# A four-layer convolution stack on 8 cores: layer 0's windows as shared 8x8 blocks instead of one overlapping window per patch

## The chip, the cores and the metric

One Trainium2 chip, 8 of its cores, each with one image of 32 channels, 128 x 128 pixels, fp32. The cores share nothing. The metric is the device time in microseconds (us) of the slowest core.

## The reference

Four layers on x (8, 32, 128, 128), each `x = x + layer(group_norm(x))`, the group norm being per channel. Only layer 0 matters here:

```python
q  = conv2d(conv2d(x, q_w, 0), q_dw, 1, groups=c)          # 1x1, then depthwise 3x3
kv = conv2d(conv2d(x, kv_w, 0), kv_dw, 3, groups=2 * c)    # 1x1 to 64, then depthwise 7x7
k, v = kv[:, :c], kv[:, c:]
out = ifft2(fft2(patchify(q, 8)) * fft2(patchify(k, 8))).real   # per 8x8 patch
out = (out - mu) / sqrt(var + 1e-5) * ln_w + ln_b          # over the channels
out = conv2d(out * v, proj_w, 0) + proj_b
```

Layers 1 to 3 are 3x3 convolutions with gelu, gates, batch norms and skips.

## The kernel before

An image is cut into 4 bands (`BLK`) of 32 rows, so a band's 32 channels fill 32 of the 128 partitions. A band has 4 x 16 patches of 8x8: two halves (`half`) of two patch rows, 16 columns each; over the four bands a half has 128 patches, 64 per row quarter (`NQP`).

**Windows.** For each patch column the normalized image is cut on ScalarE and VectorE (`cut_kv`, L842, L1128) into strips `kvs` 14 pixels wide, with 3 pixels of overlap on each side, so neighbouring strips hold the same pixels twice. A *window job* (L477) makes the 1x1 convolution and turns pixels onto partitions at once: the stationary operand is 8 x 14 = 112 (or 84) pixels of one strip, the moving one the 128 columns of `wkv`. Four such matmuls fill one of 4 PSUM banks, which ScalarE evicts (L817) into `kvt`. Q has its own strips `qs` (cut on POOL, L1407) and jobs of 100 pixels (L485). Every fp32 matmul is two instructions in the trace.

**Depthwise steps.** `patch_conv` (L518) applies the 7x7 depthwise convolution and the 8x8 Fourier transform as one matrix per channel: `tk` for K (made on the chip by `make_tk`, L454, copied by VectorE, L1169), `tv` for V (loaded; pixels only). A step does 4 channels of all 64 patches of each row: two pieces of window rows by K and V, 16 matmuls of 128 columns, then Q's four (L529). K and V go to the two column halves of the array. ScalarE evicts a step in five operations (L830, L835), VectorE multiplies K by Q (`product`, L1080), POOL scales V (`affine`, L1424). Banks alternate, so a step waits for the evictions of the one two before.

**Parts.** The work goes in four parts (half, cc), cc being a half of the channels, 4 steps each (`STEPS`). Part (1,1) alone already does 8 channels of half the patches per step (`nch > CG`), 32 matmuls of 64 columns. The order is written out by hand, the same on each engine:

- windows (0,0) with `make_tk` between its K/V and Q jobs, 4 steps; windows (0,1), 4 steps, with the lower half's strips cut between;
- windows (1,0); under them `inverse_early` (L536) and the layer norm of half 0 on VectorE (`center` L1090 and L1092, `variance` L1096, `scale` L1105), ScalarE (squares L847, roots L851) and POOL (`gate` L1432, `add_bias` L1437);
- `transposes` (L567), then 4 steps each with a `project` (L587) of half 0;
- 5 windows of (1,1), 2 steps, 3 windows, `inverse_late` for blocks 0 and 1, 2 steps, `inverse_late` for 2 and 3, and half 1's layer norm, transposes, projections, statistics (L1122) and the next group norm (POOL's root, L1384). POOL sets the pads of layer 1 (L1472 to L1478) behind the last transpose.

**DMAs.** All on SP's queue but one: image bands, constants, Q and K tables, V tables, late weights (for layers 1 to 3), then x again in rows, and behind the last step the late constants and the experts. `late` is a buffer of its own.

Of the kernel before, what the change touches and what calls it, by code (L numbers as in the profile page):

```python
# [6 lines left out]
ALU = mybir.AluOpType  # L7
# [27 lines left out]
PIECES = [(0, 8), (8, 16), (16, 24), (0, 8), (8, 14)]  # L35
HALF_PIECES = (0, 1, 2), (3, 4)
STRIP_TOP = -HALO, -HALO + PIECES[2][1]
STRIP_H = PIECES[2][1], PIECES[4][1]
MKV = [PATCH * WIN, (WIN - PATCH) * WIN]
# [6 lines left out]
JP = W // PATCH  # L46
NPAT = 2 * JP * BLK
# [4 lines left out]
STEPS = CC // CG  # L52
WJ = BANK // P
NWG = JP // WJ
NWP = WJ * BLK

WINDOW_BANKS = 4


def window_jobs(half, cc):  # L60
    kv = [(i, wg) for wg in range(NWG) for i in HALF_PIECES[half]]
    q = [(len(PIECES) + quarter, wg) for quarter in range(2) for wg in range(NWG)]
    return kv + q if cc == 0 else kv


JOBS, FIRST_JOB, N_JOBS = {}, {}, 0
for _part in ((0, 0), (0, 1), (1, 0), (1, 1)):
    JOBS[_part], FIRST_JOB[_part] = window_jobs(*_part), N_JOBS
    N_JOBS += len(JOBS[_part])
# [51 lines left out]
def build(nc, bands_in, rows_in, data_in, const_in, late_data_in, late_const_in, ktoep_in, qtoep_in, vtab_in, experts_in, out):  # L121
    ctx = ExitStack()
    with ctx:
# [8 lines left out]
        late = sb("late", N_LATE_DATA)  # L132
# [5 lines left out]
        xs = sb("xs", (GR + HALO) * W)  # L138
# [4 lines left out]
        KVS, QS = JP * STRIP_H[0] * WIN, JP * QHALF_H * WINQ  # L143
        SLOTS = len(PIECES) + 1
        KVT = SLOTS * C * NQP
        LAYER0, ARENA = columns([("spec", CN), ("vpix", CN // 2), ("qt", CN), ("kvs", KVS), ("qs", QS),
# [6 lines left out]
        LATE = ARENA - N_LATE_CONST  # L153
# [10 lines left out]
        def d(name):  # L164
            if name in LATE_DATA:
                return late[:, LATE_DATA[name][0]:LATE_DATA[name][0] + LATE_DATA[name][1]]
            return data[:, DATA[name][0]:DATA[name][0] + DATA[name][1]]
# [46 lines left out]
        xs_top = region(LAYER0["vb"][0], HALO * W)  # L214
        x_top = xs_top.rearrange("p (y w) -> p y w", w=W)
# [5 lines left out]
        kvs = layer0("kvs").rearrange("p (j y x) -> p j y x", j=JP, x=WIN)  # L221
        qs = layer0("qs").rearrange("p (j y x) -> p j y x", j=JP, x=WINQ)
        kvt = layer0("kvt").rearrange("p (s v c n) -> p s v c n", s=SLOTS, v=2, c=CC)
        vb = layer0("vb").rearrange("p (n c) -> p n c", c=C)

        zb = [spec_n[:, NB * b:NB * (b + 1), :] for b in range(LB)]
# [4 lines left out]
        def by_pixel(bank):  # L231
# [3 lines left out]
        zv = ring_b  # L235
# [26 lines left out]
        strip_pad, kvs_act, kvs_top, kvs_dve, kvs_edge, qs_pool, qs_edge = (  # L262
            sem(n) for n in ("strip_pad", "kvs_act", "kvs_top", "kvs_dve", "kvs_edge", "qs_pool", "qs_edge"))
        win_full, win_ev = sem("win_full"), sem("win_ev")
        kv_full, q_full, k_first, k_ev, spec_ready, v_ev = (
# [47 lines left out]

        def half_of_last(v, h):

            at = BANK * (CH - 1) + BANK // 2 * h
            return v[:, at:at + BANK // 2]
# [8 lines left out]
        def slot(i, cc):  # L326

            return i if i < 2 else 2 + cc if i == 2 else i + 1

        def window(half, cc, n):  # L330

            i, wg = JOBS[half, cc][n]
            bank = ps[:, (FIRST_JOB[half, cc] + n) % WINDOW_BANKS, :]
            if i < len(PIECES):
                m = (PIECES[i][1] - PIECES[i][0]) * WIN
                return (kvt[0:m, slot(i, cc), :, :, NWP * wg:NWP * (wg + 1)],
                        bank[0:m].rearrange("p (v c n) -> p v c n", v=2, c=CC))
            return (qt[0:MQ, :, i - len(PIECES), NWP * wg:NWP * (wg + 1)],
                    bank[0:MQ].rearrange("p (c n) -> p c n", c=C))

        def step_part(half, cc, step):


            if (half, cc) == (1, 1):
                return CC * cc + 2 * CG * (step % 2), 2 * CG, slice(NQP // 2 * (step // 2), NQP // 2 * (step // 2 + 1))
            return CC * cc + CG * step, CG, slice(0, NQP)

        def step_number(half, cc, step):
            return STEPS * (2 * half + cc) + step

        def strip_parts(buf, top, j0, j1, y0, y1):


            win = buf.shape[3]
            o = (win - PATCH) // 2
            row = top + y0
            src = x_top[:, row + HALO:row + HALO + y1 - y0, :] if row < 0 else x_raw[:, row:row + y1 - y0, :]
            parts = []
            for a, b in ((max(j0, 0), min(j1, 1)), (max(j0, 1), min(j1, JP - 1)), (max(j0, JP - 1), min(j1, JP))):
                if a < b:  # L360
                    first = o if a == 0 else 0
                    width = win - first - (o if b == JP else 0)
                    x0 = PATCH * a - o + first
                    span = src[:, :, x0:x0 + PATCH * (b - a - 1) + width]
                    if b - a == 1:
                        parts.append((buf[:, a, y0:y1, first:first + width], span))
                    else:
                        parts.append((buf[:, a:b, y0:y1, :], sliding(span, b - a, PATCH, width)))
            return parts

        def x_bank(half, b):

            return xq.rearrange("p (g q) w -> p g q w", g=BLK)[:, :, HR * half // BLK:HR * (half + 1) // BLK, PATCH * JB * b:PATCH * JB * (b + 1)]

# [5 lines left out]
        def _(sp):  # L380

            for (n0, n1), land in zip(RAW_PARTS, raw_land):
                sp.dma_start(xs[:, BANK * n0:BANK * n1], bands_in[:, HALO * W + BANK * n0:HALO * W + BANK * n1]).then_inc(land, 16)
            sp.dma_start(const[:, :], const_in).then_inc(const_land, 16)
            sp.dma_start(xs_top, bands_in[:, 0:HALO * W]).then_inc(raw_above, 16)
# [5 lines left out]
            sp.dma_start(xs[:, GR * W:], bands_in[:, (HALO + GR) * W:]).then_inc(raw_below, 16)  # L391
# [23 lines left out]
        def _(pe):  # L415
# [42 lines left out]
            def window_job(half, cc, n):  # L458


                i, wg = JOBS[half, cc][n]
                job = FIRST_JOB[half, cc] + n
                if (half, cc) == (1, 1) and n < WINDOW_BANKS:

                    pe.wait_ge(x0_add, n + 1)
                elif job >= WINDOW_BANKS:
                    pe.wait_ge(win_ev, job - WINDOW_BANKS + 1)
                if i < len(PIECES):
                    if cc == 0:

                        pe.wait_ge(kvs_edge, half + 1)
                        if half == 0:
                            pe.wait_ge(*((kvs_act, 1), (kvs_act, 2), (kvs_dve, 1), (kvs_act, 3))[wg])
# [1231 lines left out]
```

## Time and profile before

| | |
|---|---|
| median of 3 runs | 344.5 us (343.79 to 344.74) |
| the profiled execution | 345.15 us, span of its slowest core 343.1 us |
| spans of the cores | 339.7 to 343.1 us |
| TensorE busy | 317.4 us, 93% |
| VectorE, ScalarE, POOL busy | 226.7, 158.2, 125.0 us |
| moved by DMA | 14.57 MB |

Times in the rows are counted from the start of the span of one profiled execution. "PE" is TensorE's matmuls, "PEld" its weight loads, "DVE" VectorE, "ACT" ScalarE, "POOL" GpSimd. Busy times of pipelined matmuls overlap, so from start to start is the better measure of their pace.

### The profile page before, as it was taken

How to read it: one execution, taken by the hardware profiler on the slowest of the kernel's cores; microseconds unless marked ns; L12 is line 12 of the kernel's file. 1: busy time of each engine (PE TensorE's matmuls, PEld its weight loads, DVE VectorE, ACT ScalarE, POOL GpSimd, SP SyncE). 2: the span in 40 equal slices, each digit the busy share in tenths (PEclk: the TensorE clock that was granted, in tenths of full speed). 3: DMA queues.
4: the chain of work that ended last, by engine and by line, in shares of the span. 5: the costliest groups of instructions: out<-in, count | busy, mean ns of one | idle time of the engine just before them, and what ended most of it. 6: DMA issues, size and time to landing. Idle time of an engine off the chain costs nothing.

```text
span 343.1 us, 8444 instructions; the slowest of 8 cores (339.7 to 343.1 us)
## 1 busy us (share of the span) xinstructions
PE 317.4 (93%) x3638; PEld 199.8 (58%) x3638; DVE 226.7 (66%) x432; ACT 158.2 (46%) x279; POOL 125.0 (36%) x162
## 2 busy tenths in 40 slices
PE   8499999988989997799999999997999599999995
PEld 3399999975968985467774433333433133433343
DVE  3731625078988558968623926999899899871455
ACT  1345279697759677359233042200765400386200
POOL 1340255035403336869320014330833386473100
PEclk9879999999999999989999999999999899999999
DMA  7998000007000005100000000000000000000033
GB/s 191 312 268 221 2 2 4 0 2 246 1 2 2 4 2 138 26 1 4 2 4 0 2 0 2 1 2 0 2 2 0 2 0 3 0 2 2 2 122 124
DMA packets 3270, 14.57 MB, mean 42 GB/s; under 512 B 382, under 2 KB 894, under 8 KB 2590
## 3 DMA queue, kind: packets, MB, share of 16 engines
q1 hardware_dynamic: 3186, 13.91, 13.8%
q8 instruction: 29, 0.48, 0.6%
q0 software_dynamic: 48, 0.13, 0.1%
q14 instruction: 7, 0.06, 0.1%
HBM read 11.94 MB, written 2.10 MB: 41 GB/s over the span
## 4 chain that ended last, share of the span: by engine, by line
PE 59%; DVE 24%; ACT 7%; issue 4%; DMA 3%; POOL 2%; SPq 1%; DVEq 0%; POOLq 0%
PE ps L598 24%; PE ps L477 8%; PE ps L611 6%; PE ps L518 5%; ACT arena L830 4%; DMA arena<-q_toeplitz 3%; DVE arena L1302 3%; DVE arena L1054 3%; PE ps L708 2%; DVE arena L1105 2%; PE ps L485 2%; PE ps L454 2%; PE ps L440 2%; DVE arena L1270 2%; DVE arena L1264 1%
## 5 line engine op out<-in xcount | busy, mean ns | idle before, releaser
L598 PE MATMUL ps<-arena,late 128*32 128x512 f32 (+3 forms) x840 | 84.7, 560 | 0.1
L598 PEld LDWEIGHTS ps<-arena,late 128*32 128x32 f32 x840 | 31.0, 109 | 52.3 <-issue 48.6
L1080 DVE TENSOR_TENSOR arena<-ps,arena 64x256 f32<-64x256 f32 x64 | 27.1, 423 | 28.2 <-ACT arena L830 27.7
L1400 POOL COPY arena<-arena 64x512 f32<-64x512 f32 x32 | 27.3, 855 | 47.3 <-DVE arena L1309 15.8
L598 PE MATMUL ps<-arena,l3w 128*32 128x512 f32 (+3 forms) x432 | 41.7, 546 | 0.2 <-DVE arena L1054 0.2
L817 ACT ACTIVATE arena<-ps 112x512 f32<-112x512 f32 (+2 forms) x56 | 31.9, 595 | 19.3 <-PE ps L477 9.8
L812 ACT ACTIVATE arena<-xs,small 128x512 f32<-128x512 f32 (+2 forms) x27 | 18.1, 755 | 43.3 <-DVE small L1044 43.3
L477 PE MATMUL ps<-data,arena 128*112 128x128 f32 (+1 forms) x320 | 36.3, 274 | 0.2 <-DVE arena L1143 0.2
L477 PEld LDWEIGHTS ps<-data,arena 128*112 128x112 f32 (+1 forms) x320 | 35.2, 172 | 1.7 <-issue 1.6
L518 PE MATMUL ps<-arena,tk 112*64 112x128 f32 (+3 forms) x320 | 31.6, 253 | 2.0 <-ACT arena L835 1.9
L598 PEld LDWEIGHTS ps<-arena,l3w 128*32 128x32 f32 x432 | 17.9, 108 | 24.4 <-issue 23.2
L830 ACT ACTIVATE arena<-ps 32x512 f32<-32x512 f32 (+1 forms) x48 | 28.2, 588 | 8.3 <-PE ps L518 7.3
L518 PE MATMUL ps<-arena,tv 112*64 112x128 f32 (+3 forms) x320 | 31.7, 253 | 0.0
L518 PEld LDWEIGHTS ps<-arena,tk 112*64 112x64 f32 (+1 forms) x320 | 28.7, 136 | 4.6 <-issue 2.3
L1424 POOL TENSOR_TENSOR arena<-arena,data 128x256 f32<-128x256 f32 x16 | 11.7, 730 | 49.1 <-ACT arena L835 49.1
L518 PEld LDWEIGHTS ps<-arena,tv 112*64 112x64 f32 (+1 forms) x320 | 28.7, 136 | 0.0
L1059 DVE COPY arena<-arena 64x512 f32<-64x512 f32 x32 | 14.3, 446 | 19.1 <-ACT arena L977 11.7
L1395 POOL TENSOR_SCALAR arena<-xs,small 64x512 f32<-64x512 f32 (+2 forms) x27 | 22.8, 853 | 0.9 <-DVE small L1044 0.9
L1054 DVE TENSOR_SCALAR arena<-xs,small 64x512 f32<-64x512 f32 (+2 forms) x27 | 21.4, 863 | 0.1
L611 PE MATMUL ps<-arena,late 128*32 128x192 f32 (+4 forms) x432 | 20.5, 352 | 0.2 <-DVE arena L1054 0.2
L419 PE MATMUL ps<-tk 128*128 128x512 f32 x30 | 17.8, 726 | 1.5 <-DVE tk L1145 1.5
L611 PEld LDWEIGHTS ps<-arena,late 128*32 128x32 f32 x432 | 15.9, 111 | 5.4 <-issue 1.0
(131 smaller groups left out, 484.8 us busy)
## 6 DMA issues: line engine op xcount, KB each, us to landing
xs<-x_rows SPq DMA_DIRECT2D x1, 2048.0 KB, 8.2
arena<-k_toeplitz SPq DMA_DIRECT2D x1, 1568.0 KB, 17.1
xs<-x_bands SPq DMA_DIRECT2D x3, 512.0 KB, 6.1
out<-xs SPq DMA_DIRECT2D x3, 512.0 KB, 3.5
late<-late_weights SPq DMA_DIRECT2D x1, 1376.0 KB, 26.0
tv<-v_table SPq DMA_DIRECT2D x1, 896.0 KB
arena<-experts SPq DMA_DIRECT2D x1, 720.0 KB, 7.2
tv<-v_table SPq DMA_DIRECT2D x1, 672.0 KB
```

Of the source, the lines that this page charges most:

```text
L419: nc.tensor.matmul(ps[:, bank, :], rows[:, 0:P], rows[:, 0:BANK], start=True, stop=True)
L477: last = nc.tensor.matmul(ps[0:m, job % WINDOW_BANKS, :].rearrange("p (c j g) -> p c j g", j=WJ, g=BLK)[:, :, j, :], kvs[:, WJ * wg + j, y ...
L518: last = nc.tensor.matmul(ps[NF * v:NF * (v + 1), b, c:BANK:nch], t[0:MKV[h], h, ch0 + c, :], kvt[0:MKV[h], s0:s1 + 1:s1 - s0, v, ch0 - CC ...
L598: last = nc.tensor.matmul(ps[C * r:C * (r + 1), n if bank is None else bank, W * q.start:W * q.stop], w[:, r, dx, :], buf[:, q0 + q.start: ...
L611: last = nc.tensor.matmul(ps[C * r:C * (r + 1), n, to0:to1], w[:, r, dx, :], eighths(buf[:, q0 + q.start:q0 + q.stop, x0:x0 + W])[:, :, :, ...
L812: nc.scalar.activation(nin[0][:, q0:q1, LEFT:LEFT + W], xq[:, q0:q1, :], ACT.Identity, bias=nmr, scale=rstd).then_inc(nin_a, 1)
L817: nc.scalar.activation(to, bank, ACT.Copy).then_inc(win_ev, 1)
L830: last = nc.scalar.activation(spec[to:to + p1 - p0, :, sub, ch0:ch0 + nch], bank[p0:p1], ACT.Copy)
L1054: nc.vector.tensor_scalar(nin[1][64:P, q0 + 1:q1 + 1, LEFT:LEFT + W], xq[64:P, q0:q1, :], rstd[64:P, :], nmr[64:P, :], ALU.mult, ALU.add). ...
L1080: last = nc.vector.tensor_tensor(part, bank[NF * s:NF * (s + 1)], part, ALU.mult)
L1395: nc.gpsimd.tensor_scalar(nin[1][0:64, q0:q1, LEFT:LEFT + W], xq[0:64, q0:q1, :], rstd[0:64, :], nmr[0:64, :], ALU.mult, ALU.add).then_inc ...
L1400: nc.gpsimd.tensor_copy(inner(hid[1], n, 0, 0, 64), inner(hid[0], n, 0, 0, 64)).then_inc(hid_l, 1)
```

## The change

Layer 0 keeps the normalized image as plain 8x8 blocks `xn` (5 block rows, 18 block columns, the block grid shifted by the halo of 3), without overlap. A K/V window job now makes the 1x1 results of four pairs of neighbouring blocks: 128 pixels on the partitions. Even patches (`e` = 0 in `kvt`) need exactly such a pair per piece. Odd patches need the right block of one pair and the left block of the next: two DMAs per piece copy them within SBUF (`odd_windows`), partitions 64 to 127 onto 0 to 63 and the reverse, each 64 partitions of 1152 floats. A *side* job makes the one pair that lies behind the last even patch. `MKV` becomes 128 for both pieces, so K and V tables grow.

All steps do 8 channels (`NCH`) of the even or the odd patches. Half 1 does the even patches of both channel halves first, then the odd ones (`STEP_ORDER`). Window jobs of the next part go between the steps of half 0 (`BETWEEN`); all others run under half 0's layer norm. `make_tk` comes behind all windows of (0,0). Layer norm blocks hold even or odd patches alone, transposes take from both. POOL makes the lower two block rows. The late weights are loaded behind the last step, into the end of the arena.

```diff
+N_PIECES = GR // PATCH + 1
+MKV = [2 * PATCH * PATCH] * 2
+NCH = 2 * CG
+NM = JP // 2
+NEO = NM * BLK
+NE = NEO + BLK
+SLOTS = 6
+PARTS = (0, 0), (0, 1), (1, 0), (1, 1)
+NEW_PIECES = (1, 2, 0), (3, 4)
 def window_jobs(half, cc):
+    kv = [(KV, i, mg) for mg in range(2) for i in NEW_PIECES[half]]
+    kv.insert(len(NEW_PIECES[half]), (SIDE, NEW_PIECES[half], None))
+    return kv + [(Q, row, wg) for wg in range(NQP // NWP) for row in range(2)] if cc == 0 else kv
...
+STEP_ORDER = [(0, cc, step) for cc in range(2) for step in range(STEPS)]
+STEP_ORDER += [(1, cc, 2 * odd + step) for odd in range(2) for cc in range(2) for step in range(2)]
+def spread(first, end, n):
+    return [(first + (end - first) * i // n, first + (end - first) * (i + 1) // n) for i in range(n)]
+BETWEEN = spread(FIRST_JOB[0, 1], END_JOB[0, 1], STEPS) + spread(FIRST_JOB[1, 0], FIRST_JOB[1, 0] + N_KV[1, 0], STEPS)
...
         @block.sync
-            sp.dma_start(late[:, :], late_data_in).then_inc(late_land, 16)
-            sp.wait_ge(kvs_dve, 2)
-            sp.wait_ge(qs_pool, 2)
-            sp.wait_ge(kvs_act, 5)
+            def odd_windows(part):
+                for i in NEW_PIECES[part[0]]:
+                    even, odd = (kvt_flat[:, slot(i, part[1]), e] for e in range(2))
+                    sp.wait_ge(win_ev, piece_jobs(part, i))
+                    sp.dma_start(odd[0:NF], even[NF:P]).then_inc(odd_land[part], 16)
+                    sp.dma_start(odd[NF:P, 0:C * NE - BLK], even[0:NF, BLK:]).then_inc(odd_land[part], 16)
+            odd_windows((0, 0))
+            odd_windows((0, 1))
+            sp.wait_ge(xn_dve, 2)
+            sp.wait_ge(xn_act, 1)
+            sp.wait_ge(qs_edge, 2)
             sp.dma_start(xs[:, 0:PIX], rows_in).then_inc(x_land, 16)
+            odd_windows((1, 0))
+            odd_windows((1, 1))
             sp.wait_ge(kv_full, 4 * STEPS)
+            sp.dma_start(region(LATE + N_LATE_CONST, N_LATE_DATA), late_data_in).then_inc(late_land, 16)
...
         @block.tensor
             def window_job(n):
+                (half, cc), (kind, i, group) = JOBS[n]
+                if kind == KV:
+                    for m in range(WJ):
+                        at = P * (WJ * group + m)
+                        last = nc.tensor.matmul(bank.rearrange("p (c j g) -> p c j g", j=WJ, g=BLK)[:, :, m, :],
+                                                xn_flat[:, i, at:at + P], wkv[:, cc], start=True, stop=True)
+                elif kind == SIDE:
+                    for at, piece in enumerate(sorted(i)):
+                        last = nc.tensor.matmul(bank[:, P * at:P * (at + 1)], xn_flat[:, piece, P * NM:P * (NM + 1)], wkv[:, cc],
+                                                start=True, stop=True)
...
             def patch_conv(n):
+                if odd:
+                    pe.wait_ge(odd_land[part], 32 * len(NEW_PIECES[half]))
+                    if half == 1:
+                        pe.wait_ge(odd_land[0, cc], 32 * len(NEW_PIECES[0]))
+                else:
+                    pe.wait_ge(win_ev, FIRST_JOB[part] + N_KV[part])
+                for c in range(NCH):
+                    for h in range(2):
+                        for v, t in ((0, tkv), (1, tvv)):
+                            last = nc.tensor.matmul(ps[NF * v:NF * (v + 1), b, c:BANK:NCH], t[:, h, ch0 + c, :],
+                                                    kvt[:, slot_pair(half, cc, h), odd, v, ch0 - CC * cc + c, 0:NEO],
+                                                    start=h == 0, stop=h == 1)
...
             def transposes(half, b):
                 if half == 0:
-                    pe.wait_ge(z_dve, b + 1)
+                    pe.wait_ge(z_dve, 2 * (b // 2) + 2)
...
-                elif b < LB - 1:
-                    pe.wait_ge(z_pool, b + 1)
                 else:
-                    pe.wait_ge(z_dve, LB + 1)
+                    pe.wait_ge(z_pool, LB - 1)
+                    if b >= 2:
+                        pe.wait_ge(z_dve, LB + 1)
...
-            for n in range(len(JOBS[0, 0])):
-                if n == NWG * len(HALF_PIECES[0]):
-                    make_tk()
-                window_job(0, 0, n)
+            windows(0, END_JOB[0, 0])
+            make_tk()
...
+            for n in range(2 * STEPS):
+                patch_conv(n)
+                windows(*BETWEEN[n])
+            windows(BETWEEN[-1][1], BETWEEN[-1][1] + 1)
+            inverse_early()
+            windows(BETWEEN[-1][1] + 1, N_JOBS)
             for b in range(LB):
                 transposes(0, b)
+            for b in range(LB):
+                patch_conv(2 * STEPS + b)
+                project(0, b)
+            patch_conv(3 * STEPS)
             for b in range(2):
                 inverse_late(b)
+            for n in range(3 * STEPS + 1, 4 * STEPS):
+                patch_conv(n)
...
         @block.scalar
+            normalize_blocks(side_blocks(0, 3))
+            normalize_blocks([inner_blocks(2)])
+            windows(0, END_JOB[0, 0])
+            for n in range(2 * STEPS):
+                patch_conv(n)
+                windows(*BETWEEN[n])
...
+            patch_conv(3 * STEPS)
             for b in range(2):
                 squares(1, b)
+            patch_conv(3 * STEPS + 1)
             for b in range(2):
                 deviations(1, b)
+            patch_conv(3 * STEPS + 2)
+            patch_conv(3 * STEPS + 3)
             for b in range(2, LB):
+                squares(1, b)
+            for b in range(2, LB):
+                deviations(1, b)
+            for b in range(LB):
                 transposed(1, b)
...
         @block.vector
+            product(3 * STEPS)
             for b in range(2):
                 center(1, b)
+            product(3 * STEPS + 1)
             for b in range(2):
                 variance(1, b)
+            product(3 * STEPS + 2)
             scale(1, 0)
+            product(3 * STEPS + 3)
             scale(1, 1)
...
         @block.gpsimd
             cut_q(0)
+            pool.wait_ge(raw_below, 16)
+            lower_pieces()
             pool.wait_ge(bn_step, 1)
```

## Rows read from the trace of the kernel before

**Rows 1.** The stages: us from:to, busy us (instructions) by engine, granted clock, DMA share, GB/s.

```profile
...
8.60:15.00 6.40, 1.92 (x7) 0.79 (x5) 4.07 (x12) 0.68 (x2) 0.98 (x3) 0.93 0.98 290
15.00:21.60 6.60, 6.57 (x34) 6.57 (x35) 3.98 (x7) 3.87 (x5) 5.89 (x6) 0.55 1.02 334
46.00:80.50 34.50, 32.26 (x441) 30.75 (x440) 16.09 (x35) 29.13 (x55) 14.66 (x18) 1.00 0.10 28
80.50:99.90 19.40, 16.98 (x133) 13.73 (x132) 17.05 (x27) 13.22 (x28) 6.55 (x6) 1.00 0.16 63
146.90:150.20 3.30, 3.30 (x65) 2.92 (x65) 1.18 (x2) 2.17 (x4) 3.25 (x14) 0.54 0.00 0
...
```

**Rows 2.** The chain that ended last, in order of time: start, us, what.

```profile
...
21.62 10.48 PE ps L477 x96
32.10 6.99 PE ps L454 x64
...
46.07 1.92 PE ps L518 x32
...
81.41 1.10 PE ps L536 x4
...
99.91 0.66 PE ps L567 x4
...
102.47 0.44 PE ps L529 x8
102.91 1.01 PE ps L587 x32
...
118.55 2.02 PE ps L518 x64
120.56 0.47 PE ps L529 x16
...
136.39 1.94 PE ps L536 x8
...
152.28 0.56 POOL small L1384
...
195.88 1.53 PE ps L723 x12
...
```

**Rows 3.** The timeline of ScalarE: start, us, engine, line, operation.

```profile
...
55.88 1.80 ACT L830 ACTIVATE arena<-ps 64x512 f32<-64x512 f32 x3
57.70 0.77 ACT L835 ACTIVATE arena<-ps 64x256 f32<-64x256 f32 x2
58.50 2.55 ACT L817 ACTIVATE arena<-ps 112x512 f32<-112x512 f32 x5
...
71.03 1.28 ACT L842 ACTIVATE arena<-xs,small 128x154 f32<-128x154 f32 x2
...
```

**Rows 4.** The timelines of POOL, VectorE and TensorE near layer 0's end.

```profile
...
143.64 1.26 POOL L1437 TENSOR_TENSOR arena<-arena 128x512 f32<-128x512 f32 x1 [0.63 <-DVE arena L1105]
...
149.14 1.51 POOL L1478 MEMSET arena<- 128x1632 f32 x1
...
145.48 0.69 DVE L1108 TENSOR_TENSOR arena<-arena 128x512 f32<-128x512 f32 x1
...
150.20 0.70 DVE L1122 BATCH_NORM_STATS2 small<-ps 128x6 f32<-128x512 f32 x1 [1.01 <-PE ps L587]
...
146.81 3.34 PE L587 MATMUL ps<-arena,data 128*32 128x128 f32 x64
...
```

**Rows 5.** The groups by form, VectorE: count, busy us, mean ns.

```profile
...
L1090 DVE TENSOR_REDUCE small<-ps 128x16 f32<-128x512 f32 x8 | 5.5, 686 | 2.5 <-PE ps L536 2.5
...
```

**Rows 6.** DMA issues: size of one in KB, median us from issue to landing.

```profile
...
late<-late_weights SPq DMA_DIRECT2D x1, 1376.0 KB, 26.0
...
arena<-experts SPq DMA_DIRECT2D x1, 720.0 KB, 7.2
...
arena<-late_constants SPq DMA_DIRECT2D x1, 609.5 KB, 4.5
...
```

More of the change, by code:

```diff
@@ L46 @@
 JP = W // PATCH
+NJB = JP + 2
 NPAT = 2 * JP * BLK
@@ L341, in step_part @@
[L341 to L346, printed above, removed]
-        def step_number(half, cc, step):
[L349 to L357, printed above, removed]
-            parts = []
[L359 to L368, printed above, removed]
@@ new lines, in q_strips @@
+        def q_strips(half):
+            o = KQ // 2
+            src = x_raw[:, HR * half + HALO - o:HR * half + HALO - o + QHALF_H, :]
+            parts = []
+            for a, b in ((0, 1), (1, JP - 1), (JP - 1, JP)):
+                first = o if a == 0 else 0
+                width = WINQ - first - (o if b == JP else 0)
+                x0 = PATCH * a - o + first
+                span = src[:, :, x0:x0 + PATCH * (b - a - 1) + width]
+                if b - a == 1:
+                    parts.append((qs[:, a, :, first:first + width], span))
+                else:
+                    parts.append((qs[:, a:b, :, :], sliding(span, b - a, PATCH, width)))
@@ L456, in make_tk, with xn_ready @@
                     last.then_inc(tk_full, 1)
[L458 to L473, printed above, removed]
-                    y0, y1 = PIECES[i]
-                    m = (y1 - y0) * WIN
-                    for j in range(WJ):
-                        last = nc.tensor.matmul(
-                            ps[0:m, job % WINDOW_BANKS, :].rearrange("p (c j g) -> p c j g", j=WJ, g=BLK)[:, :, j, :],
-                            kvs[:, WJ * wg + j, y0:y1, :].rearrange("p y x -> p (y x)"), wkv[:, cc], start=True, stop=True)
+            def xn_ready(i):
+                if i < 3:
+                    pe.wait_ge(xn_act, 2 if i == 2 else 1)
+                    if i < 2:
+                        pe.wait_ge(xn_dve, 2 - i)
+                else:
+                    pe.wait_ge(xn_pool, 1)
@@ L488, in window_job @@
-                last.then_inc(win_full, 1)
-            def windows(half, cc):
-                for n in range(len(JOBS[half, cc])):
-                    window_job(half, cc, n)
-            def patch_conv(half, cc, step):
-                end = FIRST_JOB[half, cc] + len(JOBS[half, cc])
-                n = step_number(half, cc, step)
-                ch0, nch, sub = step_part(half, cc, step)
-                b = 4 + step % 2 * 2
+                    y0 = PATCH * patch_row(half, i)
+                    for m in range(WJ):
+                        j = 2 * (WJ * (group % 2) + m) + group // 2
+                        last = nc.tensor.matmul(bank[0:MQ].rearrange("p (c j g) -> p c j g", j=WJ, g=BLK)[:, :, m, :],
+                                                qs[:, j, y0:y0 + WINQ, :].rearrange("p y x -> p (y x)"), wq, start=True, stop=True)
@@ L500, in patch_conv, with windows @@
+                last.then_inc(win_full, 1)
+            def windows(first, end):
+                for n in range(first, end):
+                    window_job(n)
+            def patch_conv(n):
+                half, cc, step = STEP_ORDER[n]
+                part = half, cc
+                ch0, sub = step_part(cc, step)
+                odd = step // 2
+                b = 4 + n % 2 * 2
                 if n >= 2:
@@ L827, in patch_conv, with windows @@
+            def windows(first, end):
+                for n in range(first, end):
+                    window_job(n)
+            def patch_conv(n):
+                half, cc, step = STEP_ORDER[n]
+                ch0, sub = step_part(cc, step)
+                bank = ps[:, 4 + n % 2 * 2, :].rearrange("p (q n c) -> p q n c", c=NCH, q=2)
                 act.wait_ge(kv_full, n + 1)
                 for p0, p1, to in ((0, NF, 0), (NRE, NF, NF), (0, NRE, NF + NRE)):
-                    last = nc.scalar.activation(spec[to:to + p1 - p0, :, sub, ch0:ch0 + nch], bank[p0:p1], ACT.Copy)
+                    last = nc.scalar.activation(spec[to:to + p1 - p0, :, sub, ch0:ch0 + NCH], bank[p0:p1], ACT.Copy)
```

396 lines of the change are left out of this document (174 added, 222 removed).

## The prediction

> **What bounds the kernel now.** I read the busy time by stage first [rows 1], then the chain that ended last [rows 2], then the ScalarE, tail and operation rows [rows 3 to 5] and the DMA issues [rows 6]. Layer 0 fills the span up to the normalization of layer 1, whose reciprocal root starts at 152.28 [rows 2]; the change touches nothing behind that but where the late weights lie. So the question is by how much 152.28 moves. The reader should see that the limit changes five times on the way:
>
> - 21.6 to 46.1: TensorE alone. Windows of part (0,0) 10.48 us for 96 instructions (two per matmul), K tables 6.99 for 64, Q windows another 64, then the first depthwise step at 46.07 [rows 2]. That is 0.109 us per instruction with 128 moving columns, at full clock.
> - 46 to 81.4: TensorE and ScalarE by turns, 32.3 and 29.1 us busy of 34.5 [rows 1]. A step costs TensorE 1.92 + 0.47 but ScalarE 1.80 + 0.77, some 2.62 from step to step [rows 2, 3]; it then idles while windows run alone.
> - 81.4 to 99.9: VectorE's layer norm, 17 of 19.4 us busy [rows 1]. The half-1 windows lie under it.
> - 100.5 to 136.4: steps of half 1 with projections, 1.92 + 0.44 + 1.01 per step, then windows of part (1,1) alone on TensorE, then steps with ScalarE and the layer norm alternating.
> - 136.4 to 152.3: a chain of POOL and VectorE [rows 4], then transposes and projections at half clock, 0.54 [rows 1].
>
> **What the depthwise steps cost.** All sixteen steps become the form that part (1,1) has already: 8 channels, half of the patches. That form is in the trace: 64 instructions of 64 columns in 2.02 us against 32 of 128 columns in 1.92, and 0.47 for Q [rows 2]. I take 1.95 + 0.47 = 2.42, so 192 additional matmuls are free within 0.1 us a step. The larger contraction (128 rows for 112 and 84) adds no columns.
>
> **What the windows cost.** K/V windows go from 160 matmuls to 90: instructions 96, 96, 64, 64 become 54, 54, 36, 36. The stationary operand grows from 112 to 128 columns, and so it does for the K tables (64 instructions, number unchanged). Lower bound of one is 0.109 as now; the only row with 128 stationary and 128 moving columns is the 12 instructions in 1.53 us, 0.1275 each [rows 2], the first of which still pays for the switch. I take the middle, 0.118. The Trainium skill (TensorE: Matmul & The Clock Gate, section "LDWEIGHTS (loading the stationary operand)") has a load take its columns over 1.2 in ns, an estimated 107 for 128 columns, hidden under the moving operand; by it 0.109 would stand and the gain below would be 1.9 us larger. This is rival A.
>
> **Stage by stage, after.**
> 1. Windows (0,0): 54 x 0.118 = 6.4; Q 64 x 0.109 = 7.0; tables 64 x 0.118 = 7.6. The tables now come last, so the first step also waits for VectorE's last table copy, 0.9 (0.2 to start, 0.69 long; before it was under the Q windows). 21.6 + 21.8 = **43.4** for 46.1 (bounds 42.3 and 44.5). The batch norm constants slide behind the copies and delay the first product by about 1 us, which the second step covers.
>  The normalizations before 21.6 shrink (960 elements a piece without overlap); both engines have 4 us of slack there. POOL gets two lower pieces, some 4 us from about 19, needed 40 us later.
> 2. Steps 0 to 7. TensorE per step 2.42 plus windows of the next part: 1, 2, side + 1, 2 jobs, then 1, 1, side, 2 (a job 8 instructions 0.94, side jobs 0.71 and 0.47): 3.4, 4.3, 4.1, 4.3, 3.4, 3.4, 2.9, 4.3 = 30.0 (29.2 to 30.8). ScalarE's sum is 8 x 2.62 + 10 evictions of 0.5 to 0.6 (five in 2.55 [rows 3]) + 5 side evictions of 128 elements (0.28 each, from 0.59 for 512 and 0.385 for 256) = 28: now under TensorE. The cuts of kvs there (1.28 [rows 3] and one more) are gone. One stall: step 4 needs the last window of (0,1) evicted, and ScalarE serves step 3 first: 1.95 + 2.62 + 1.10 = 5.7 from step 3's start for TensorE's 4.3, so 1.4. The first inverse needs step 7's product: steps start at 43.4, 46.8, 51.1, 55.1, 60.8, 64.2, 67.6, 70.5; step 7 full 72.4, first three evictions done 74.5, product 75.4; TensorE is free at 75.7 after one Q job. **75.7** for 81.41 [rows 2], 5.7 earlier.
> 3. Layer norm of half 0: the same VectorE chain, 18.5 us. Under it lie 7 Q and 5 window jobs, 10.4 us of TensorE for 15 before. Two transposes instead of one now follow the last layer norm block (0.6 more). Step 8 starts at **95.4** for 100.5: 5.1 earlier.
> 4. Steps 8 to 11 with projections: 3.43 each, 13.7; step 12 ends 111.5 and two inverses run. VectorE centres both blocks 113.8 to 116.6 (0.69 an operation, 0.60 overlapped [rows 5]) behind product 12. ScalarE: squares to 117.2, evictions 13 to 119.8; product 13 and two variances, deviations to 121.4; evictions 14 and 15 to 126.65, first three of 15 at 125.85; last product **126.7** for 136.35: 9.6 earlier. The part (1,1) windows that ran alone here (64 instructions, 7 us) are gone, and ScalarE is the limit.
> 5. Tail. POOL and VectorE chain as before, moved by 9.6: third bias 144.9 becomes 135.3, fourth 146.1 becomes 136.5 [rows 4]. But a transpose now takes even and odd patches, so even the first waits for the third bias. Before, two of four transposes and projections lay under the chain. Now all four follow 135.3. TensorE has been idle since 129.7 by then, and the trace shows what follows that: 1.92 of 6.4 us busy before 15.0, then a granted clock of 0.55 [rows 1]. At 1.2 GHz: transpose 0.85, x 0.86, transpose 0.85, two projections 1.67 each (3.34 for two [rows 4]); then, at full clock, two transposes 1.4, two projections 2.1: 144.7. Statistics 0.8, then 1.3 to the reciprocal root; POOL's pads end at 146.4, 3.8 behind the last transpose. **146.9** for 152.28. The tail costs 4.3 more than before.
>
> Sum: 2.6 + 3.1 - 0.6 + 4.5 - 4.3 = 5.3 us. All low clock in the tail gives 4.2, all high 8.0. Window bounds: 208 instructions before the first inverse, by 0.009 more or less: 1.9 more to 2.0 less.
>
> The Trainium skill (same page, section "The HAM clock gate (the 'warmup' mystery)") says that the throttled state is the default and activity releases it; the half clock at 15 us and at 147 us [rows 1] agrees. Were there no such gate, the tail would be 2.7 shorter.
>
> **DMAs and queues.** Twenty copies of 288 KB within SBUF are added on SP's queue. Part (0,0) is issued at about 24 to 28 behind the tables (1 MB more there, 1.4 MB of late weights less), needed at 51.1. The nearest rows are the late constants and the experts, issued 0.4 us apart: 1330 KB landed in 7.6 us [rows 6]. At that rate six take 10 us: landed by 43. Part (0,1): last pair issued at about 61.3, 3.3 us, needed at 67.6. Half 1's have over 15 us. Each waits on SP alone; queued behind them is only the x load, which now goes out at about 62, 15 us sooner, and is wanted at 94. The late weights go behind step 15 (121.9): 2.7 MB with their followers, 14 us at the same rate, wanted at 147. Even the 26.0 us of the old issue, queued behind all tables [rows 6], would cost 1 us.
>
> **Time.** The profiled execution took 345.15 with a span of 343.1. 5.3 less gives 337.8 and 339.85; the median shown, 344.5, is 0.65 lower, so 339.2.
>
> **Rivals.** No change that can be told is within 0.3%, 1 us.
> - Forecast, gain 3.5 to 7: 339.2 (337.5 to 341). Chance 0.50.
> - A. Weight load hidden, or the clock back early in the tail: 5.3 + 1.9 = 7.2, 337.3; both, 10, 334.5. For it: loads of 112 columns hide fully now. Chance 0.22 beyond 7.
> - B. Windows at 0.1275 and the tail all at 1.2 GHz: 5.3 - 2.0 - 1.1 = 2.2, 342.3. For it: the one row at 0.1275, the 0.54. Chance 0.14 between 1 and 3.5.
> - C. Change without effect: layer norm and tail take back everything; the tail would have to cost 9.6 more, not 4.3. Only with all four projections as slow as 2.7 us. Chance 0.07.
> - D. Slower: the copies within SBUF of part (0,0) land late and step 2 waits. Its place is step 2 at 51.1, from there the delay goes through to the end. It decides when they land after 56.4: 1.7 MB in the 23 us from 33, 74 KB a us. The old late weights moved 1376 KB in 26.0, 53 a us [rows 6]; at that the copies land at 65.5, 14 us late, and the kernel takes 353. Against it: that issue was mostly queueing. Chance 0.07.
>
> Faster 0.86, same 0.07, slower 0.07. Range 334.5 to 342.7, leaving out C, D and the edges of A and B.
>
> **What would show it.** Steps of 64 instructions at 1.9 to 2.0 everywhere; windows 6.4 us for 54; step 0 at 43.4; first inverse at 75.7; no wait on the copies at steps 2 and 6; last product 126.7; TensorE idle over 5 us, then a low clock with four projections behind the third bias; reciprocal root at 146.9. It is wrong if a step waits for a copy, if the layer norm stretches when x lands and copies run beside it, or if window instructions pass 0.13.

## The result, and the profile after

The change makes the kernel slower. Over ten runs each the median is 348.3 us after and 345.0 before, ratio 1.007 with a 95% interval of 1.0044 to 1.0097; 339.2 was forecast. In some executions cores are held at a lower clock and take longer, whatever the kernel (on the chip of e1 to e4 cores 0 to 3 in all of them, on that of e5 to e8 one or more pairs in most): such executions are left out of the ratios, such cores out of the last column of the table of experiments, and the medians of e1 to e8 stand beside that of the kernel before on the same chip alone. The profiled execution took 347.48 us with a span of 345.2. Behind the reciprocal root of layer 1 nothing moved, so the question is again when it starts: 155.50 in the slowest core, 152.28 before.

The chain that ended last, of that core (start, us, what). L541 are K/V windows, L516 K tables, L579 and L589 K/V and Q of a step, L597 inverses, L628 transposes, L641 x, L870 and L877 evictions of windows; in the experiments the same lines stand one to three further down.

```profile
20.15 2.68 PE ps L541 x24
...
33.16 7.15 PE ps L516 x64
40.31 0.83 issue
41.14 2.09 PE ps L579 x64
...
66.60 2.02 PE ps L579 x64
68.73 4.39 issue
73.13 0.91 PE ps L589 x8
...
75.19 3.61 PE ps L579 x64
...
82.51 3.58 PE ps L597 x16
...
102.91 1.10 PE ps L628 x8
104.01 2.01 PE ps L579 x64
...
143.45 1.27 POOL arena L1477
144.76 1.12 PE ps L628 x4
145.88 1.71 PE ps L641 x2
```

These lines answer to [rows 2]: a window instruction takes 2.68 / 24 = 0.112 us, a depthwise step (L579) the 2.02 of before, step 0 starts at 41.14 for 46.07, the first inverse at 82.51 for 81.41, step 8 at 104.01 for 100.57. In the middle stands "issue" for 4.39 us: TensorE is in the middle of step 6's Q work and waits for nothing that the profile names. (The 0.83 us of "issue" at 40.31 is another thing: the first step's wait for the last table copy, forecast at 0.9.) The stretches of the same core, as in [rows 1] (us, busy by engine, granted clock, DMA share, GB/s):

```profile
...
60.00:68.70 8.70, 8.70 (x231) 8.27 (x227) 3.37 (x8) 6.28 (x13) 2.27 (x4) 1.00 0.96 251
68.70:72.90 4.20, 0.03 (x2) 0.00 (x0) 0.00 (x0) 2.48 (x5) 1.71 (x3) 0.99 0.86 226
72.90:82.50 9.60, 9.37 (x122) 8.78 (x122) 3.37 (x8) 4.00 (x9) 0.98 (x2) 0.65 0.04 14
```

TensorE does nothing for 4.2 us; from 60 on the DMA engines were 96% busy; and the idle time costs twice, since the granted clock behind it is 0.65, in the mean of its two levels: the next step takes 3.61 for 2.02. The DMA issues (size of one, median us from issue to landing), which answer to [rows 6]:

```profile
arena<-arena SPq DMA_DIRECT2D x10, 288.0 KB, 4.4
arena<-arena SPq DMA_DIRECT2D x10, 287.0 KB, 5.1
...
xs<-x_rows SPq DMA_DIRECT2D x1, 2048.0 KB, 13.1
```

x is issued at 61.97, right behind the last copies of part (0,1). What TensorE lacks, as e1, e4 and e5 show below, can be seen in the view of the DMA queues cut to one microsecond, 70 to 71 here and, for core 2 of the kernel before, 68 to 69 (queue: packets, MB, share):

```profile
q1 hardware_dynamic: 12, 0.20, 90.7%
q8 instruction: 1, 0.02, 8.9%
```

```profile
q8 instruction: 1, 0.02, 6.7%
```

Instructions come through the same 16 DMA engines, in packets of 16 KB (0.51 MB in 31). In the kernel before the packets of the steps come 8 and 12 us apart (48, 56, 68), and nothing runs beside them. After, a step issues twice as many instructions in about the same time, and they come 5 to 7 us apart (core 2: 45, 51, 58), until the next is late: 70. In all eight cores the stall stands at the same instruction, behind the 4th of 16 Q instructions of step 6; it lasts 1.06 to 4.39 us, 1.87 in the mean; and it ends 2.6 to 3.4 us behind the start of the microsecond in which that packet is moved.

The Trainium skill (Runtime: NRT & Kernel Launch, section "Instruction fetch mechanics") says that instructions are refilled in blocks of 16 KiB over a DMA queue that the sequencer drives, mostly hidden. The packets here have that size; that they are hidden does not hold for the one that falls due in step 6 while the load of x fills the engines.

A milder core shows a second loss. Core 3, whose stall was 1.29, starts its first inverse at 76.58; its chain goes on:

```profile
76.58 3.58 PE ps L597 x16
...
81.25 0.60 ACT arena L877
81.84 0.50 ACT ps L909
...
82.37 0.69 DVE small L1143
...
95.17 0.49 ACT arena L870
...
95.80 3.13 PE ps L628 x16
```

ScalarE's squares (L909), with which the variance begins, stand in its program behind the eviction of the second Q window (L877), and TensorE makes that window behind the four early inverses, 3.58 us. VectorE waits 2.0 us for it. At the far end the transposes wait for another window eviction (L870, behind the last deviation) and then take 3.13 us, at a granted clock of 0.61 (95.8 to 98.9), with TensorE idle before.

### The profile page after: what moved, and what is told of

It reads as the page before. It is cut to its first block, busy times and chain, and to the rows that moved or that the text cites. A ratio compares the mean times of both kernels' runs of the same rounds, so it can differ in the third digit from the quotient of the medians.

```text
span 345.2 us, 9133 instructions; the slowest of 8 cores (340.1 to 345.2 us)
## 1 busy us (share of the span) xinstructions
PE 309.7 (90%) x3978; PEld 194.1 (56%) x3978; DVE 225.8 (65%) x426; ACT 144.6 (42%) x264; POOL 126.5 (37%) x170
## 4 chain that ended last, share of the span: by engine, by line
PE 62%; DVE 23%; issue 5%; ACT 4%; DMA 3%; POOL 2%; SPq 1%; DVEq 0%; POOLq 0%
PE ps L660 24%; PE ps L579 8%; PE ps L673 6%; PE ps L541 4%; DMA arena<-q_toeplitz 3%; DVE arena L1327 3%; PE ps L552 3%; DVE arena L1101 3%; PE ps L759 2%; PE ps L516 2%; ACT arena L892 2%; PE ps L589 2%; PE ps L649 2%; DVE arena L1295 2%; PE ps L502 2%
## 5 line engine op out<-in xcount | busy, mean ns | idle before, releaser
L660 PE MATMUL ps<-arena 128*32 128x512 f32 (+3 forms) x840 | 85.3, 563 | 0.0
L660 PEld LDWEIGHTS ps<-arena 128*32 128x32 f32 x840 | 31.1, 111 | 53.0 <-issue 49.4
L660 PE MATMUL ps<-arena,l3w 128*32 128x512 f32 (+3 forms) x432 | 41.6, 545 | 0.2 <-DVE arena L1101 0.2
L579 PE MATMUL ps<-arena,tk 128*64 128x64 f32 x512 | 34.9, 229 | 4.3 <-ACT arena L892 2.0
L579 PEld LDWEIGHTS ps<-arena,tk 128*64 128x64 f32 x512 | 32.8, 144 | 7.3 <-issue 4.6
L579 PE MATMUL ps<-arena,tv 128*64 128x64 f32 x512 | 34.9, 229 | 0.1
L579 PEld LDWEIGHTS ps<-arena,tv 128*64 128x64 f32 x512 | 32.8, 144 | 0.0
L541 PE MATMUL ps<-data,arena 128*128 128x128 f32 x160 | 20.5, 280 | 1.1 <-ACT arena L877 1.1
L673 PE MATMUL ps<-arena 128*32 128x192 f32 (+4 forms) x432 | 20.6, 353 | 0.2 <-DVE arena L1101 0.2
L541 PEld LDWEIGHTS ps<-data,arena 128*128 128x128 f32 x160 | 18.8, 192 | 1.7 <-ACT arena L877 1.3
L673 PEld LDWEIGHTS ps<-arena 128*32 128x32 f32 x432 | 16.9, 111 | 4.4 <-issue 1.0
L589 PE MATMUL ps<-arena,tq 100*64 100x64 f32 x256 | 11.3, 232 | 4.4 <-issue 4.4
```

Of the source, the lines that this page charges most:

```text
L541: last = nc.tensor.matmul(bank.rearrange("p (c j g) -> p c j g", j=WJ, g=BLK)[:, :, m, :], xn_flat[:, i, at:at + P], wkv[:, cc], start=Tru ...
L579: last = nc.tensor.matmul(ps[NF * v:NF * (v + 1), b, c:BANK:NCH], t[:, h, ch0 + c, :], kvt[:, slot_pair(half, cc, h), odd, v, ch0 - CC * c ...
L589: last = nc.tensor.matmul(ps[NF * s:NF * (s + 1), b + 1, i:BANK // 2:NCH // 2], tqv[0:MQ, c, :], qt[0:MQ, c, :, sub], start=True, stop=True)
L660: last = nc.tensor.matmul(ps[C * r:C * (r + 1), n if bank is None else bank, W * q.start:W * q.stop], w[:, r, dx, :], buf[:, q0 + q.start: ...
L673: last = nc.tensor.matmul(ps[C * r:C * (r + 1), n, to0:to1], w[:, r, dx, :], eighths(buf[:, q0 + q.start:q0 + q.stop, x0:x0 + W])[:, :, :, ...
```

## The experiments

Stages are read from each run's profile: start of step 0, first inverse, step 8, start of the last operation of VectorE's last product (0.42 us long), start of the root; means over the eight cores of one execution. The forecast gave the end of that product, 126.7, which is 126.3 here; and it was built on the slowest core, whose step 0 before started at 46.07, 0.7 above the mean. The last column is the mean span of the cores over all executions against that of the kernel before on the same chip.

| | step 0 | inverse | step 8 | product | root | span |
|---|---|---|---|---|---|---|
| forecast | 43.4 | 75.7 | 95.4 | 126.3 | 146.9 | |
| before | 45.4 | 80.8 | 99.9 | 135.3 | 151.8 | |
| after | 41.9 | 78.4 | 100.4 | 132.7 | 152.6 | |
| e1 x late | 41.6 | 75.4 | 98.0 | 130.1 | 149.9 | -1.7 |
| e2 squares early | 41.7 | 77.8 | 98.6 | 130.7 | 150.6 | -0.5 |
| e3 both | 41.4 | 75.2 | 95.9 | 128.3 | 148.4 | -3.5 |
| e4 16 instructions ahead | 41.4 | 75.7 | 98.1 | 130.5 | 150.5 | -1.1 |
| e5 4 instructions ahead | 42.0 | 78.2 | 100.5 | 132.9 | 152.8 | +0.2 |
| e6 e3 without copies | 41.9 | 75.8 | 96.3 | 128.8 | 148.9 | -3.5 |
| e7 e3, warm tail | 41.7 | 75.5 | 96.0 | 128.2 | 146.1 | -5.1 |
| e8 e3, warm layer norm | 41.7 | 75.5 | 95.4 | 128.0 | 148.1 | -3.7 |
| e9 e3, e7 and e8 | 41.4 | 75.3 | 95.1 | 127.7 | 145.6 | -5.7 |
| e10 x early, no copies | 42.0 | 76.5 | 99.1 | 131.4 | 151.3 | |
| e11 before, warm tail | 45.3 | 80.7 | 99.8 | 135.2 | 150.2 | -1.1 |

**e1, x late.**

```diff
             sp.wait_ge(qs_edge, 2)
+            sp.wait_ge(kv_full, 2 * STEPS)
             sp.dma_start(xs[:, 0:PIX], rows_in).then_inc(x_land, 16)
```

> The x load (2 MB) waits for step 7 in place of going out behind the copies of part (0,1), so it starts near 73 us in place of 62. Theory F: TensorE's stall inside step 6 (1.1 to 4.4 us over the cores, in which it waits for no semaphore) is its next block of instructions, queued on the DMA engines behind the x load. Then no core shows more than 0.3 us there, the first inverse starts within 1 us of 76 on every core, the slowest core's root of layer 1 comes 2 to 5 us sooner than 155.5, and the ratio to the kernel before falls from 1.007 to about 0.995. Rival G, the copies of part (0,1) alone do it: the stall stays above 1 us on most cores. Rival H, the stall is covered later anyway by the layer norm: it goes, and the ratio stays within 0.3% of 1.007.

Median 348.1 for 348.6 of the kernel before on the same chip. No core has the stall. In core 4 the 64 instructions of step 6's K and V end at 68.96 and its 16 for Q follow in 0.47 us, whole. The packet comes between 64 and 67 in all cores. The first inverse gains 2.9 us, the root 2.7. Of the rivals in that text, G falls, since the copies of part (0,1) are still there, and H falls, since the gain reaches the root. The load of x meets an instruction packet here too (core 4: x from 72.2 to 84.3, the packet at 78), but behind step 7, where TensorE runs inverses and windows, and nothing stalls there.

**e2, squares early.**

```diff
-                if n == 2:
+                if n == 1:
                     squares(0, 0)
```

> Only the order on ScalarE is changed: the squares of the first two layer norm blocks come ahead of the eviction of the second Q window job, which TensorE makes only behind the early inverses. Theory S: the 2.0 us that VectorE waits ahead of its first variance go, and the last layer norm block of half 0 ends 1.9 us sooner on each core; with the stall still there the ratio goes from 1.007 to about 1.002. Rival: TensorE, by then out of windows, is the limit again through its low clock, and less than 0.7 us reaches the end.

Median 349.2: the stall is still there (0.83 to 2.55 us) and covers the gain in the slowest core. But from inverse to step 8 it is 20.7 us for 22.1, so the order cost 1.3, less than the 1.9 expected.

**e3, both.**

> Both edits: x load behind step 7, squares ahead of the second Q eviction. If the two losses are separate they add up: root of layer 1 near 149 on all cores, ratio 0.988 to 0.992. If one hides the other, it is no better than the better of the two by more than 0.3%.

Median 346.29 (345.59 to 346.88) for 348.64 of before: the change with these two lines is faster, by 2.35 us in the median and by 3.5 in the spans of cores 4 to 7; no interval can be given for it. The parts add up: from step 0 to step 8 the changed kernel takes 58.6 us, e1 56.4, e2 56.9, and e3 54.6.

**e4, the block moved.** Eight small matmuls at the very start of TensorE's program shift everything behind them in the blocks.

```diff
             keep_warm(GNB, 6)
+            for _ in range(8):
+                nc.tensor.matmul(ps[:, GNB, 0:32], tk[:, 0:P], tk[:, 0:32], start=True, stop=True)
```

> The changed kernel with 8 tiny matmuls (32 columns, 32 instructions with their weight loads) added where TensorE idles at the start. Theory F: the stall sits at a fixed number of instructions from the start, so it moves 32 instructions forward in the program, from behind 4 of the 16 Q matmul instructions of step 6 to about 52 of the 64 K/V ones of that step, on every core. Rival, a contention for SBUF or PSUM with the arriving x: it stays where it was in the work, or spreads over several instructions.

A matmul is two instructions in the trace, not four, so these were 16. The stall of step 6 did not move, it vanished: the packet was moved between 64 and 66, 3 to 6 us sooner than in the changed kernel. What shows instead, in some cores, is the wait for the copies before step 6. Core 3's chain:

```profile
60.69 6.42 DMA arena<-arena
67.11 0.14 issue
67.25 2.09 PE ps L579 x64
```

They took 6.42 us from issue to landing, and step 6 starts 0.5 to 0.7 us late in four cores. That agrees with the fetch as the cause, since nothing but the position of the instructions was changed. In core 2 the packet after that was late instead (73), and a window job stops just ahead of its last instruction:

```profile
73.33 1.87 PE ps L541 x15
75.20 0.56 issue
```

As a test of the place at step 6 it is inconclusive, hence the next.

**e5, four instructions.** As e4, with `range(2)`.

> The changed kernel with 2 small matmuls (8 instructions of 32 columns) put ahead of everything else on TensorE, once; 0.3 us of work in its idle start. Theory (a block of TensorE's instructions is fetched late, through the DMA engines, behind the copies and the load of x; the block ends at a fixed number of instructions of the program): the stall moves 8 instructions to the front, from behind the 4th of the 16 Q instructions of step 6 to 4 instructions ahead of the end of its K and V instructions, in every core that still shows it, 1 to 4 us long. Rival (the stall belongs to the work that stands there: the Q operands, a bank, a wait that the trace does not show): it stays behind the 4th Q instruction.

With the same slip of two: 4 instructions, not 8. The stall moved by exactly 4, in all eight cores, from behind the 4th Q instruction to ahead of the first, 1.14 to 2.68 us long. Core 4's timeline of TensorE (start, us, operation, idle time before):

```profile
67.92 0.22 PE L579 MATMUL ps<-arena,tv 128*64 128x64 f32 x1
70.11 0.69 PE L589 MATMUL ps<-arena,tq 100*64 100x64 f32 x16 [1.97 <-issue]
```

The stretches up to the stall in core 4, of the changed kernel and then of e5, show the same place counted from the start of the program:

```profile
0.00:71.00 71.00, 61.84 (x848) 55.29 (x849) 31.34 (x69) 33.44 (x65) 25.62 (x45) 0.95 0.64 183
0.00:69.00 69.00, 60.82 (x848) 54.47 (x849) 31.60 (x69) 33.41 (x65) 25.72 (x45) 0.98 0.65 195
```

So the stall belongs to a position in the program, behind TensorE's 848th matmul instruction, and not to the work that stands there. The gap in core 2 of e4 stands behind the 975th, 127 further; a packet holds about 128 (31 packets for 3978 matmul instructions and as many loads). The packet is in 67, the stall ends at 70.1, as in the changed kernel.

**e10, x alone.** The changed kernel, copies left out; x still waits for the last window of part (0,1).

```diff
-            odd_windows((0, 0))
-            odd_windows((0, 1))
+            sp.wait_ge(win_ev, FIRST_JOB[0, 1] + N_KV[0, 1])
...
-                                                    kvt[:, slot_pair(half, cc, h), odd, v, ch0 - CC * cc + c, 0:NEO],
+                                                    kvt[:, slot_pair(half, cc, h), 0, v, ch0 - CC * cc + c, 0:NEO],
```

> The changed kernel without the twenty copies (odd steps read the even buffer, so the odd patches' results are those of the even ones), the load of x still issued when the last window of part (0,1) is evicted, at about 62. Is x alone enough to make the stall of step 6? Theory X (the load of x, 2 MB in one piece, is what the block of instructions is queued behind): stall in most cores at step 6, 1 to 4 us. Theory Q (it is the queue of copies and x together): no stall, or under 0.7 us. The place may shift by the waits left out.

Between the two: stalls in four of eight cores, 0.40, 0.67, 0.94 and 1.77, at the old place again (core 1):

```profile
69.47 0.12 PE ps L581 x4
69.59 1.77 issue
71.35 0.57 PE ps L581 x11
```

x alone is enough for some; with the copies ahead of it, it is all cores and longer. But without the copies x also goes out 2 to 3 us sooner (59.4 to 61.2 for 62.0 to 63.7), so the share of the copies is not separated from that of the time. Neither theory as written came true: half the cores stall, up to 1.8 us. Which core gets which length, I did not settle.

**e6, no copies**, on top of e3, in the same way.

> The version with the late x load and the early squares, without the twenty copies within SBUF: odd steps read the even buffer and wait for its last window as even ones do (the odd patches' results are then those of the even ones). What is left of the copies' price shows. Theory 1 (they cost under 1 us once x is out of their way: 0.6 us at step 6 in some cores): 345.3 to 346.3. Theory 2 (DMA traffic beside the steps costs the forecast's missing gain, by contention on SBUF or by waits at steps 2 and 6): under 344.

The spans decide it, since the medians (355.6 for 356.7) are those of cores at a lower clock. Theory 1, and less: the root starts no sooner than in e3 (148.9 for 148.4, and 0.5 of that is there at step 0 already), and the spans gain 3.5 as in e3. Twenty copies are free once x is out of their way. This also drops rival D.

**e7, warm tail**, on top of e3.

```diff
                 inverse_late(b)
+            pe.wait_ge(ln_var, LB + 1)
+            keep_warm(0, 5)
             for bs in ((0, 1), (2, 3)):
```

> The version with the late x load and the early squares, with five more matmuls of 512 columns (4.3 us at full clock) into bank 0 behind the last inverse, where TensorE idles for 5.2 us before the third bias. Theory (the idle time ahead of the four transposes costs the clock, and the low clock 2 to 3 us on the chain): granted clock 1.00 from 136 to 140, two transposes, one x and two projections at half their length, root of layer 1 sooner by 2 to 2.8 us, time 343.5 to 344.5. Rival (the tail is set by POOL, ScalarE's copies and the statistics, the clock is cover only): under 0.7 us, time 345.6 to 346.5.

The timeline of TensorE in core 4, of e3 and then of e7:

```profile
129.61 1.12 PE L642 MATMUL ps<-xs,const 128*128 128x512 f32 x2
135.93 1.11 PE L629 MATMUL ps<-const,arena 128*128 128x128 f32 x4 [5.20 <-POOL arena L1478]
136.84 1.92 PE L642 MATMUL ps<-xs,const 128*128 128x512 f32 x2
138.54 1.06 PE L629 MATMUL ps<-const,arena 128*128 128x128 f32 x4
139.53 2.24 PE L650 MATMUL ps<-zt,data 128*32 128x128 f32 x64
```

```profile
130.93 4.56 PE L482 MATMUL ps<-tk 128*128 128x512 f32 x10
135.33 1.02 PE L642 MATMUL ps<-xs,const 128*128 128x512 f32 x2
136.66 0.66 PE L629 MATMUL ps<-const,arena 128*128 128x128 f32 x4 [0.31 <-POOL arena L1480]
137.15 1.02 PE L642 MATMUL ps<-xs,const 128*128 128x512 f32 x2
138.01 0.60 PE L629 MATMUL ps<-const,arena 128*128 128x128 f32 x4
138.54 1.96 PE L650 MATMUL ps<-zt,data 128*32 128x128 f32 x64
```

From the third bias on it is the same work; the transposes and x take 0.53 to 0.6 of their time, since the granted clock from 136 to 140 is 1.00 for 0.50. Product to root takes 17.9 us in all cores for 19.9 to 20.3; the root is 2.3 us sooner, as the theory had it; ratio to before 0.984 (0.981 to 0.987).

**e8, warm layer norm**, on top of e3: `keep_warm(LB, 3)` ahead of half 0's transposes, and the last deviation behind the last window eviction.

> The version with the late x load and the early squares; three more matmuls of 512 columns (2.6 us) into bank 4 behind the last window job of half 0's layer norm, where TensorE idles for 3.2 us, and ScalarE evicts the last window ahead of the last standard deviation instead of behind it. Theory (the transposes wait for that eviction and then run at a low clock, 3.25 us for 16 instructions): transposes at 0.07 us an instruction, step 8 starts 1 to 1.5 us sooner, time 344.8 to 345.5. Rival (VectorE's last layer norm block sets step 8, the transposes lie beside it): under 0.5 us.

Core 4's timeline of TensorE:

```profile
90.22 2.74 PE L482 MATMUL ps<-tk 128*128 128x512 f32 x6
92.80 1.04 PE L629 MATMUL ps<-const,arena 128*128 128x128 f32 x8
94.79 1.10 PE L629 MATMUL ps<-const,arena 128*128 128x128 f32 x8 [0.95 <-DVE arena L1160]
```

Half the transposes now lie under the layer norm, all at full clock. Inverse to step 8 takes 19.9 in all cores for 20.7: 0.8, between the two theories. It is the clock and not the order of the eviction: in e7, which has neither edit of e8, cores 2 to 4 had full clock there (1.00 from 91 to 95.5), transposes of 2.26 us behind the same wait of 3.24 for the eviction, and the same 19.9. Of the 0.8, 0.6 reaches the root, counted from step 0 (106.4 for 107.0); step 0 itself started 0.3 later in this execution.

**e9, all of it.**

> Late x load, early squares, matmuls in TensorE's idle time of the tail and of the layer norm, last window evicted ahead of the last deviation: all in one. If the parts add up: first inverse at 75.5, step 8 19.9 later, last product 32.4 later, root of layer 1 17.9 later, 145.7 in the mean of the cores, 6 us under the kernel before; time 0.979 to 0.985 of before. Rival (what one part gives the other takes back: the warm layer norm lengthened the tail from 19.9 to 20.1): 0.985 to 0.99.

339.0 us (338.21 to 339.93) for 344.76 of before, ratio 0.983 (0.980 to 0.986). This version beats the kernel before, where the change alone had a ratio of 1.007. The parts add up: step 8 is 0.8 sooner than in e3, and the tail takes e7's 17.9.

**e11, the kernel before with a warm tail**: `keep_warm(0, 2)` behind its first two late projections.

> The kernel before, with two more matmuls of 512 columns (1.7 us) behind its first two late projections, where TensorE idles for 2.3 us ahead of its last two transposes. What of the gain of the warm tail has nothing to do with the change? Theory (only two transposes, two projections follow at the low clock there): root of layer 1 sooner by 0.7 to 1.3 us, ratio 0.996 to 0.998. Rival (nothing, the clock falls all the same): 0.999 to 1.001.

342.55 us, ratio 0.994 (0.992 to 0.996); the root 1.6 us sooner, more than I had thought. The stage that had 0.54 in [rows 1], in core 3 now:

```profile
146.00:148.00 2.00, 1.38 (x33) 1.13 (x36) 1.86 (x3) 1.20 (x3) 0.57 (x6) 1.00 0.00 0
```

So of e9's 5.8 us some 2.2 are to be had without the change. 3.5 remain to it: 339.0 against 342.55. Whether the kernel before would gain from a warm layer norm too was not tried.

## Why the prediction was wrong

The root was forecast at 146.9 and starts at 152.6 in the mean of the cores, 5.7 late, and at 155.5 in the slowest. Stage by stage, by the table:

- **Start, 1.5 early.** Step 0 at 41.9 for 43.4. 0.7 of it is that the forecast went from the slowest core (46.07) and the table has means (45.4). The rest is the disputed window instruction: it takes 0.112, near the lower bound of 0.109, not 0.118 or rival B's 0.1275, over 118 of them 0.7 us. Part of rival A came true. The Trainium skill (TensorE: Matmul & The Clock Gate, section "LDWEIGHTS (loading the stationary operand)") has a load take its columns over 1.2 in ns, an estimated 107 for 128 columns. That is under the 112 ns from one instruction to the next here, so the trace agrees.
- **Steps 0 to 7 without the stall, 1.6 late.** The form is 2.02 + 0.47 as in [rows 2], where I took 2.42, and eight window instructions take 1.09 with the switch of shapes, where I took 0.94. The stall at step 4 was forecast at 1.4 and is there, 1.45 (step 4 starts at 59.39 in the slowest core).
- **The stall at step 6, 2.6 late in the mean, 7.5 in the worst core (36.5 and 41.3 us from step 0 to the first inverse, for 33.8 in e1). This is the step that failed**, under "DMAs and queues": "queued behind them is only the x load, which now goes out at about 62, 15 us sooner, and is wanted at 94". I priced a load of 2 MB by who waits for x. What was queued behind it was TensorE's own program, and the change had doubled the rate at which that is used. Before, the same load went out 15 us later, when its steps of half 0 were nearly over. e1, e4, e5 and e10 show that the fetch behind the load is the cause; that it also takes the doubled rate is argued, as no run had the one without the other. The stall itself is 1.87 in the mean, and the low clock behind it (0.65 in the slowest core) comes on top.
- **The same step, second point:** the last copies of part (0,1) were given 3.3 us and take 4.7 to 5.2, up to 6.4 in e4. That cost 0.5 to 0.7 at step 6 in four cores of e4, and nothing that e6 could find. Rival D named the copies and its place was wrong: the delay was the fetch behind them.
- **Layer norm, 2.4 late** (22.1 for 19.7). "The same VectorE chain, 18.5 us" left out ScalarE's order: 1.3 by e2 (1.8 by e1 against e3), and about 0.8 at its end for a low clock in the transposes, by e8. I had written of less TensorE work under the layer norm, and not drawn from it that its clock falls there too.
- **Steps 8 to 15, 1.4 late** (32.3 for 30.9). 0.7 of it in the four steps with projections, the first of them at a low clock, the rest in ScalarE's chain behind them.
- **Tail, right in its mechanism, 0.7 early**: 19.9 for 20.6. TensorE idle 5.2 us, half clock, four projections behind the third bias. The forecast called it 4.3 dearer than before and left it at that; it is 3.4 (16.5 before), and e7 takes 2.3 of that back for two lines.

Sum: -1.5 + 1.6 + 2.6 + 2.4 + 1.4 - 0.7 = 5.8, against 5.7 read directly (rounding). In the mean of the cores the change is thus only 0.8 us behind the kernel before at the root (152.6 for 151.8). The remaining 2.9 us, up to the slowest core, are mostly the spread of the stall (4.39 there for 1.87 in the mean): the metric takes the worst of eight, and before, the roots lay within 2 us (150.6 to 152.5), after within 4.4 (151.1 to 155.5). Contention with the copies has no share that shows: from step 0 to the root e3 takes 107.0 and e6 106.9.

## What to carry to other kernels

A bulk load has a price even if nobody waits for its data: ask which instruction packets will be due while it fills the DMA engines, and how fast the engine with the shortest instructions uses them up. If a chain shows "issue" in the middle of a uniform run, put a few instructions ahead of it: if the gap moves by as many, it is the fetch. Where TensorE idles ahead of a chain that sets the end (3.2 and 5.2 us here), dummy work in the gap is worth trying before the chain itself is rebuilt. When work is merged or moved, go once through each other engine's program for an order that was harmless only because both halves had been made by then.

## What the runs showed that I had not expected

- TensorE stalled for want of instructions when its packets were 5 to 7 us apart and a 2 MB load was issued ahead of one; with the load behind the steps (e1) it did not. The kernel before, with packets 8 and 12 us apart and no load beside its steps, has no such gap.
- The stalled engine goes on 2.6 to 3.4 us behind the start of the microsecond in which its packet is moved, in eight cores.
- A gap of 4.4 us on TensorE was followed by 9.6 us at a granted clock of 0.65, although it was 98% busy again.
- Copies of 288 KB within SBUF took 4.4 and 5.1 us to landing in the medians, 3.2 to 9.0 in all, and cost nothing in the spans once x was out of their way (e6).
- The same idle time ahead of the same work is followed by a low clock in some cores and not in others: 3.24 us of it in e7, then 19.9 us from inverse to step 8 in three cores and 20.7 in five.
